# A block of latent attention and six layers of windowed attention with gated feed-forward: the order of each engine's steps written anew, the folding of weights moved, and three stages around the layers run sequence by sequence

## The diff under test

1. **Order of steps.** The four lists have the same steps in another order and with other lags. In the PE list `out` 1, 2 and 3 move from the `spread` steps to places among `score` and `project`; `nback` and `spread` 0 directly follow `mix` 3. A line of the table before and of the new one:

```diff
-    ("spread", 1, 1), ("var", 0, 3), ("sums", 3, 1), ("spread", 2, 1), ("out", 2, 2), ("rows", 0, 3),
+    ("down", 0, 3), ("project", 0, 0), ("out", 2, 2), ("project", 1, 0), ("project", 2, 0), ("out", 3, 2),
```

2. **Folding.** `vo` stands behind `project` 5, after the four masks of the new layer's first unit, and its loads are issued one sequence later:

```diff
                 pe.wait_ge(vo_in.sem, vo_in.done(layer, 31))
-                pe.wait_ge(keyed.sem, keyed.at(layer * BATCH, 3) if layer else 0)
-                pe.wait_ge(masked.sem, masked.at(layer * BATCH - 1, TT - 1))
+                pe.wait_ge(masked.sem, masked.at(layer * BATCH, TT - 1) if layer else 0)
...
                         pe.wait_ge(masked.sem, masked.at(u - 1, TT - 1))
-                        if layer:
-                            pe.wait_ge(vo_copied.sem, vo_copied.done(layer - 1, 3))
+                        pe.wait_ge(vo_copied.sem, vo_copied.done(layer_seq(max(u - 1, 0))[0], 3))
...
                     pe.wait_ge(masked.sem, masked.at(u, n - 1) if n else masked.at(u - 1, TT - 1))
-                    pe.wait_ge(vo_copied.sem, vo_copied.done(layer, 3))
...
                     if n == 0:
                         pe.wait_ge(z_copied.sem, z_copied.all(u, range(4 * TT - 4, 4 * TT)))
+                        pe.wait_ge(vo_copied.sem, vo_copied.done(layer, 3))
...
-                if seq == 1 and c == 0 and layer + 1 < DEPTH:
+                if seq == 2 and c == 0 and layer + 1 < DEPTH:
```

```diff
-            dve.wait_ge(x_in.sem, 16 * BATCH)
-            layer_norm(0, x_tok, n_tok)
...
+            nc.vector.memset(a_qpad[:, :, :], 0.0).then_inc(set_up.sem, 1)
+            first_head(0)
+            first_head(1)
+            ln_tail(0, x_tok, n_tok)
+            first_head(2)
+            ln_tail(1, x_tok, n_tok)
+            first_head(3)
             dve.wait_ge(consts_in.sem, 16 * CONSTS)
...
+                if b + 2 < BATCH:
+                    ln_tail(b + 2, x_tok, n_tok)
+            dve.wait_ge(late_in.sem, 16 * LATE_CONSTS)
+            nc.vector.tensor_copy(ident_bf[:, :], ident[:, :]).then_inc(casts.sem, 1)
...
-            for b in range(BATCH):
+            def first_turn(b):
...
+
+            first_turn(0)
+            first_turn(1)
             for b in range(BATCH):
...
+                if b + 2 < BATCH:
+                    first_turn(b + 2)
+            pe.wait_ge(casts.sem, 4)
+            pe.wait_ge(set_up.sem, SET_UP)
```

```diff
-                if b >= 2:
-                    sp.wait_ge(a_lowered.sem, a_lowered.done(A_GROUPS * (b - 2) + A_GROUPS - 1, A_STEPS - 1))
-                    sp.wait_ge(a_aug.sem, a_aug.done(A_GROUPS * (b - 2) + A_GROUPS - 1))
                 for g in range(A_GROUPS):
-                    for src, dst in ((a_q, a_qpad), (a_k, a_kpad)):
-                        for j in range(4):
-                            row = WIN * j + A_HD * g
-                            sync.dma_start(dst[WIN * j:WIN * j + A_HD, 4 * (b % 2) + g, :], src[row:row + A_HD, b, :]).then_inc(a_moved[b % 2].sem, 16)
+                    if b >= 2:
+                        before = A_GROUPS * (b - 2) + g
+                        sp.wait_ge(a_lowered.sem, a_lowered.done(before, A_STEPS - 1))
+                        sp.wait_ge(a_aug.sem, a_aug.done(before))
+                    for j in range(4):
+                        row = WIN * j + A_HD * g
+                        sync.dma_start(z[WIN * j:WIN * j + A_HD, 4 * (b % 2) + g::8, :], q_hat[row:row + A_HD, b::4, :]).then_inc(a_moved[b % 2][g].sem, 16)
```

```diff
+        def posts(i, n):
+
+            at = {(5, 7): ("wo",), (6, 0): ("copy", "yout", "add"), (6, 4): ("norm",), (7, 1): ("state",), (7, 2): ("back",), (7, 3): ("shift",)}
+            b = (i - 5) // A_GROUPS
+            rounds = [(i - A_GROUPS * c, c) for c in (b - 1, b) if 0 <= c < BATCH]
+            return [(kind, c) for r, c in rounds for kind in at.get((r, n), ())]
...
+                if kind == "add":
+                    slot, _ = ring("wo", b, 0)
+                    dve.wait_ge(a_yout.sem, a_yout.done(b))
...
+                    ln_head(BATCH + 2 * b, n_tok)
+                elif kind == "norm":
+                    ln_tail(BATCH + 2 * b, n_tok, n_tok)
...
+                    ln_head(BATCH + 2 * b + 1, x_tok)
+                elif kind == "state":
+                    ln_tail(BATCH + 2 * b + 1, x_tok, n_tok)
+                elif kind == "shift":
+                    slot, _ = ring("back", b, 0)
+                    dve.wait_ge(back_turned.sem, back_turned.done(b))
+                    nc.vector.tensor_copy(xs[0:64, b, WIN:WIN + SEQ], slot[0:64, 0, :])
+                    nc.vector.tensor_copy(xs[64:P, b, WIN + 1:WIN + 1 + SEQ], slot[64:P, 0, :]).then_inc(x_new.sem, 1)
```

The last sequence's turn back comes after `make_vo(0)`:

```diff
             make_vo(0)
+            pe.wait_ge(vo_copied.sem, vo_copied.done(0, 3))
+            for n in range(A_STEPS):
+                attention_step(GROUPS + 3, n)
```

6. **Epilogue** by sequence, put into the last unit's steps:

```diff
-            layer_norm(3, n_tok, n_tok)
-            dve.wait_ge(ln_out.sem, 4 * TILES)
-            for b in range(BATCH):
...
+                if (kind, n, u) == ("flip", TT - 1, last):
+                    last_head(0)
+                    last_head(1)
+                elif (kind, n, u) == ("rstd", 0, last):
+                    last_tail(0)
+                    last_tail(1)
+                    last_head(2)
+                elif (kind, n, u) == ("gated", 1, last):
+                    last_tail(2)
+            last_head(3)
+            last_tail(3)
```

341 lines of the change are left out of this document (199 added, 142 removed).

## The computation

```python
x = x + _layernorm(_L0_attn_ref(_layernorm(x, axis=-1), ...), axis=-1)
x = x + _layernorm(_L0_ffn_ref(_layernorm(x, axis=-1), ...), axis=-1)
```

```python
x = attn_layer(shift_tokens(x), Wqkv[i], q_scale[i], k_scale[i], Wo[i]) + x
x = ffn_layer(shift_tokens(x), ln_g[i], ln_b[i], W1[i], b1[i], W2[i], b2[i]) + x
```

## Baseline

| | |
|---|---|
| median of 3 runs | 2136.09 us (2131.37 to 2141.48) |
| profiled execution, its own time | 2145.36 us |
| its span in the profile | 2143.6 us |
| busy, share of the span | PE 88%, DVE 72%, POOL 51%, ACT 43% |
| stage of the six layers, from the first `project` to the last `new` | 347.8 to 2121.2 us |

### One profiled run, no edit

The page is one execution under the profiler, slowest core; times in us unless marked ns, Lnnn a source line. Parts: engine busy times, 40 slices in busy tenths (PEclk is TensorE's granted clock), DMA queues, the critical chain, the costliest instruction groups (busy, mean ns, idle before and its releaser), DMA issues.

```text
span 2143.6 us, 47126 instructions
## 1 busy us (share of the span) xinstructions
PE 1885.3 (88%) x20040; PEld 812.5 (38%) x20040; DVE 1545.3 (72%) x2524; ACT 919.2 (43%) x1460; POOL 1100.1 (51%) x822
## 2 busy tenths in 40 slices
PE   5999965789999989999999899999999999999974
PEld 2333332334334434443344344433443344334421
DVE  5545547877887778778877887788678877887733
ACT  2334421334554455445544554445444544454431
POOL 2122223655774476547655765467457654665520
PEclk9789977799999999999999999999999999999986
DMA  2200001211311122112112221131112211221100
GB/s 57 80 11 11 1 1 59 85 53 63 119 60 58 63 89 78 59 64 99 64 49 97 80 80 51 60 119 60 60 61 89 85 65 50 79 70 51 51 1 20
DMA packets 91750, 131.42 MB, mean 61 GB/s; under 512 B 16242, under 2 KB 35856, under 8 KB 91536
## 3 DMA queue, kind: packets, MB, share of 16 engines
q1 hardware_dynamic: 91540, 128.41, 17.3%
HBM read 24.54 MB, written 1.05 MB: 12 GB/s over the span
## 4 chain that ended last, share of the span: by engine, by line
PE 45%; DVE 26%; POOL 18%; issue 6%; ACT 2%; DMA 2%; SPq 1%; POOLq 0%; DVEq 0%; ACTq 0%
PE ps_z L1081 12%; DVE t L755 5%; POOL prob L493 5%; POOL prob L499 5%; PE ps_r L1003 5%; POOL prob L503 4%; POOL k_hat L489 4%; DVE pt L793 3%; PE ps_z L1074 3%; DVE n_tmp L719 2%; DVE n_tmp L717 2%; DVE t L675 2%; PE ps_s L1058 2%; DVE top L784 2%; PE ps_z L887 2%
## 5 line engine op out<-in xcount | busy, mean ns | idle before, releaser
L755 DVE TENSOR_TENSOR t<-ps_r,rot 128x1024 f32<-128x1024 f32 x384 | 453.7, 1207 | 61.6 <-PE ps_r L1003 55.3
L1003 PE MATMUL ps_r<-xs,w_qk_sb 128*128 128x512 f32 x768 | 426.6, 649 | 72.0 <-ACT sq L555 71.1
L493 POOL TENSOR_TENSOR prob<-prob,top 128x1024 f32<-128x1024 f32 x96 | 184.0, 1916 | 444.1 <-DVE top L784 444.1
L1081 PE MATMUL ps_z<-z,vo 128*128 128x512 f32 x768 | 355.5, 606 | 2.2 <-ACT z L577 2.2
L555 ACT ACTIVATE sq<-ps_r 128x512 f32<-128x512 f32 x384 | 229.5, 598 | 273.8 <-DVE t L755 273.7
L489 POOL TENSOR_TENSOR q_hat<-t 128x512 f32<-128x512 f32 x192 | 242.6, 1272 | 196.9 <-DMA t<-t 194.8
L489 POOL TENSOR_TENSOR k_hat<-t 128x512 f32<-128x512 f32 x192 | 242.3, 1278 | 35.3 <-DMA t<-t 35.3
L1074 PE MATMUL ps_z<-pt,xtk 32*128 32x512 f32 x1536 | 198.9, 632 | 63.4 <-DVE pt L793 40.1
L577 ACT ACTIVATE z<-ps_z 128x512 f32<-128x512 f32 x384 | 207.4, 598 | 77.4 <-PE ps_z L1074 76.7
L1003 PEld LDWEIGHTS ps_r<-xs,w_qk_sb 128*128 128x128 f32 x768 | 120.1, 192 | 300.3 <-ACT sq L555 199.7
L1081 PEld LDWEIGHTS ps_z<-z,vo 128*128 128x128 f32 x768 | 141.0, 191 | 183.9 <-issue 160.9
(11 more groups left out here) (188 smaller groups left out, 2585.2 us busy)
## 6 DMA issues: line engine op xcount, KB each, us to landing
t<-t SPq DMA_DIRECT2D x768, 128.0 KB, 2.1
rot<-in_dram SPq DMA_DIRECT2D x12, 512.0 KB, 4.5
w_qk_sb<-in_dram SPq DMA_DIRECT2D x24, 256.0 KB, 3.2
w_vt_sb<-in_dram SPq DMA_DIRECT2D x6, 512.0 KB, 5.2
w_o_sb<-in_dram SPq DMA_DIRECT2D x6, 512.0 KB, 6.6
z<-q_hat SPq DMA_DIRECT2D x128, 16.0 KB
w_sb<-in_dram SPq DMA_DIRECT2D x6, 341.0 KB
x_tok<-in_dram SPq DMA_DIRECT2D x4, 256.0 KB, 3.8
```

The costliest lines, as they stand in the source:

```text
L493: nc.gpsimd.tensor_tensor(s, s, top[:, (TT * u + n) % P_SLOTS, :].unsqueeze(2).to_broadcast([P, HEADS, 2 * WIN]), ALU.subtract).then_inc(l ...
L755: nc.vector.tensor_tensor(t12[:, slot, :, :], ps_r[n % 2][:, :].unsqueeze(1).to_broadcast([P, 2, SEQ]), rot[:, n // PAIRS, :, :], ALU.mult ...
L1003: nc.tensor.matmul(ps_r[n % 2][:, :], w_qk_sb[:, n, :], xs[:, seq, WIN:WIN + SEQ], start=True, stop=True).then_inc(projected.sem, 1)
L1081: ins = nc.tensor.matmul(ps_z[:, 0, :], vo[:, h, :], z[:, h, :], start=(h == 0), stop=False, skip_group_check=True)
```

## Timing with the edit

The kernel now needs 1.1% less time.

The changed kernel takes 2110.32 us in the median of 4 runs (2103.72 to 2119.6), the kernel before 2134.59 beside it: a ratio of 0.9885, 95% interval 0.9839 to 0.9931. It is faster, by 24 us where 69 were forecast (2067), and 2110 lies just inside the range. The profiled execution has a span of 2117.7 us (2143.6 before).

A forecast was written before the change was run, and what follows sets the result against it. PE was taken as first limit, each layer unit being a PE stretch and a DVE stretch. Terms -44 - 4 + 18 - 31 - 8 = -69 gave 2076, median 2067 us; range 2018 to 2112.

The forecast's parts named there:

- What follows the attention: Stage behind the attention: 46.2 us become 14.7 as only the last sequence remains, -31 us, or -27 with a long root.
- From the last `new` to the end: Epilogue: 22.4 us become 9.8, with 4.6 given back before it, so -8 us.
- The prologue: Start of the kernel: PE's first turn starts some 9 us earlier, part given back, -4 us, between -9 and 0.
- The layers: Layer units: 67.9 us each against a typical 69.8, 23 times, so -44 us.
- PE's stretch: Layer unit, `spread` 2 to `project` 3, where PE sets the pace: 36.7 - 3.9 + 5.6 = 38.4 us.
- DVE's: Layer unit, `rotate` 3 to `keyed` 1, where DVE sets the pace: 29.0 us, including 6.4 for `newton` 0.
- the folding: In the unit that holds it: little cover, priced as before at 0, between -3 and +1 for each of 5 layers.
- my 1.9: Gain forecast for each layer unit in us, 69.8 to 67.9; range 1 to 3.
- Rival (a): Layers stay as they are, the rest gives -25: 2111 us; or attention pieces cost 9.7 each; chance 0.22.
- Rival (c): Layers: the swap's loop binds three times a unit, 72.4 us typical, kernel slower at 2171 us; chance 0.09.
- The attention: Pieces added between its groups cost 6 us for each of three sequences, +18 us.
- my upper bound of 9.7: Attention, us per sequence if nothing is hidden; 2.9 if only PE's work counts.

The follow-up runs named there:

- the order alone: Kernel before with only the new order of steps, the folding's new place and changed waits: 2107.47 us, ratio 0.9866.
- the batched follow-up: Changed kernel with all that follows the attention put behind its last group, for all four sequences at once: 2086.06 us, ratio 0.976.
- The shorter root: One of three iterations left of each inverse root in the layers: changed kernel 2045.8 us, kernel before 2098.28 us.
- the deferred additions: POOL starts additions 10 and 11 after newton 0: kernel of the batched follow-up 2014.49 us (addition 9 too: 2004.78), kernel before 2101.77 us.
- the smaller pieces: Changed kernel with DVE's pieces between the attention's groups cut smaller and moved to other steps: 2100.78 us, ratio 0.9824.

## Review

### Why the prediction was off

**Direction and two stages right.** What follows the attention: forecast 14.7 us, measured 15.2. The root on 4 numbers took 1.04 us where I chose 1.1 between 0.7 and 2.9; here with ACT's last `new` of the changed kernel, and the first turn of the prologue:

```profile
2108.22 0.68 ACT L637 ACTIVATE xs<-ps_r,vec 64x512 f32<-64x512 f32 x1
...
2112.06 1.04 POOL L487 TENSOR_TENSOR ln_rs<-ln_rs,minus_half 128x4 f32<-128x4 f32 x1
```

```profile
11.96 1.97 PE L906 MATMUL ps_z<-ident,pt 128*128 128x128 f32 x8 [11.96 <-DMA xn<-in_dram]
```

From the last `new` to the end of the changed kernel it is 8.8 us (2108.90 to 2117.7) for 9.8 forecast, and that stage gave 9.1 in the experiments (45.24 of the order alone to 36.15 of the batched follow-up) for 8 forecast. The prologue gave 2.4 for 4: PE's first turn starts at 11.96 us, held by a constant's transfer, and not at some 10.9.

**The layers: the term was mis-sized, in one of its two stretches.** I split the unit into PE's stretch (`spread` 2 to `project` 3) and DVE's (`rotate` 3 to `keyed` 1) and forecast 38.4 and 29.0, and 0.5 for hand-overs. Over 19 units of the changed kernel the traces have 38.45 and 32.1 (to the next `spread` 2). The first number is exact. The second, with the hand-overs, is 2.6 too small, and the parts of the excess can be read:

- `newton` 0 takes 7.0 on average, where I carried the old order's 6.4: 0.6.
- From `rotate` 3 to `newton` 0 it is 16.9 and not 15.5. One unit in four holds the folding there and takes 19.1, about 3 more than its neighbours: 0.7 on the mean. I priced the folding at nothing because it cost the same before; that was true, but my typical unit of before, 69.8, was one without it, and my count of after had none either. The rest is waits of 0.3 to 0.7 for a projection.
- From the end of `newton` 0 to `spread` 2 it is 8.2 and not 7.1 and the 0.5. The count itself was right: it is 7.2 in every unit whose matmuls there run at the upper clock. The rest is the lower clock behind the wait for `newton` 0, for which the forecast had no term; it took the clock of the layers as 1.00 from the earlier trace rows.

The step that failed is the sentence "In the new order the additions of `rotate` 6 to 11 again fall there, so I leave 6.4". The mechanism was named and its price held at what it had been: 6.4 for `newton` 0, nothing for a wait of PE in front of `nback` (1.7 us a unit, measured) and nothing for the clock behind it (1.1). But in the old order `newton` 0 was followed on PE by work that did not need it (`project` 12 to 14, `sums`, `out` 0), and in the new one by `nback` itself. The shorter root and the deferred additions show it: the same 2.0 us of `newton` 0 are worth 1.4 a unit there and 2.8 here. With two additions deferred in both orders the new one gives 2.3 a unit, which lies above my 1.9. So the order's gain was real, and was spent on the contention and on the clock that fell behind it. The layers gave 19 us in the changed kernel and 27.5 by themselves (first `project` to the last `mean`, with the 2.7 behind it), where 44 were forecast.

Rival (a) has the nearest number, 2111, for another reason than its own: what PE waited for `square` halved, from 2.6 to 1.35 a unit, and another wait took its place; but its remark that the attention's pieces might cost all of 9.7 was nearer than my own 6. Rival (c), the swap's loop, did not bind even where three additions come late.

**The attention: +18 forecast, +36 measured, 12 a sequence, above my upper bound of 9.7.** The bound added up DVE's and PE's work. Of the 36, 16 are PE's idle time (19.5 to 35.4), and 20 are busy time for 48 matmuls more, priced at 2.9 x 3 = 8.6. By that price the other 11 are the lower clock. This stage runs at a clock that differs between executions: with nothing interleaved it takes 231 to 247 us at 0.92 to 0.85 in eight traces, and with all of it 272.6 and twice 282.4 at 0.85 and 0.82. At 0.85 on both sides (246.5 and 272.6) the difference is 26, 8.7 a sequence, inside my bounds. So my 6 was too small at an equal clock too, and beyond that a sum of durations taken at one clock has no term for what added pieces do to the clock of all the rest.

**What stays open.** Why 5 of the 21 units of the changed kernel wait 1.2 to 1.8 us ahead of `nback` and yet keep the upper clock. In the attention, whether the waits alone lower the clock, or also the small matmuls of the turns: every edit that took waits away took turns away as well, but for the smaller pieces, where the clock rose from 0.82 to 0.85 with the idle time as it was; and 0.82 and 0.85 also come from the same attention in different executions. Nor is it known why `newton` 0 is longest, 6.8 to 8.4 us, in one unit of four; it is the unit whose swaps go out beside the next layer's loads, and late swaps that bunch the additions are a guess.

### What to carry to other kernels

When an order of steps is counted, the count must be made again for each stretch with the items that only some rounds hold (here folding), and an instruction that another engine holds up must be priced by what stands behind it in the new order, not by what it cost in the old, with the clock of the matmuls behind the wait in the price. Where a short chain of small instructions is on the path and an engine with slack contends with it, make that engine wait: one wait on POOL was worth 72 to 81 us, the reordering 30. Work put between the groups of the attention, where PE waits in small pieces, cost more than its own sum; here it was cheaper behind the stage, pipelined by sequence.

### What the runs showed of the hardware

A DVE instruction of 0.22 us that meets a running POOL addition lasts until that addition ends: 1.19 to 1.33 us beside additions of 1.24, one instruction for each addition. In these traces the cost goes by the number of additions that `newton` 0 meets: with six of its instructions left out it got 1.7 us shorter, and six of them one behind the other take 1.6. By the Trainium skill (SBUF — State Buffer, Who interferes with whom) the shared ports are held for a whole instruction, and the second to come is blocked until the first ends; the trace agrees, with 1.33, 1.19 and 1.19 us beside 3.71 of three additions. An int32 shift with a single SBUF input was held too, 0.70 us instead of 0.20.

The granted clock of the same attention program, with nothing changed in it, was 0.85 in one execution and 0.92 in another, and the stage 246.5 and 231.2 us long: 15 us, as much as most of the edits here are worth. PE's idle time in it was 19.5 to 19.8 us in all eight traces, so that is the steadier number to compare.

Over the layers the mean granted clock stayed between 0.97 and 1.00, and the difference still counted: in seven traces of the new order with nothing deferred or left out of `newton` 0, 112 of 147 units have a stretch at the lower level behind the wait for it, and take 8.7 us on average from its end to `spread` 2; the other 35 take 7.20 to 7.21.
